# A two-layer transformer with state scan and experts on one core: q and k split into bf16 parts in PSUM, residual sums and C columns on other engines

## The diff under test

Each q and k projection stays in its PSUM bank until all three bf16 parts are made. ScalarE reads the bank, adds the bias and writes a part; TensorE then adds minus that part into the same bank, by a matmul with a negated identity; this is done for part 0 and part 1, and part 2 is the third reading. The scale of q goes into the weights once. Before, ScalarE wrote an f32 copy, and VectorE and GpSimd made the parts. For the 16 attention outputs and 8 scan outputs, ScalarE writes the scaled projection from PSUM to one buffer, and GpSimd adds it to the residual; before, VectorE did both at once. The copy of the C columns goes from VectorE to ScalarE and becomes a step of its own. The four matmuls of a convolution projection are two steps of the plan, two matmuls in each. A bank in use for q or k, or for such a projection, is out of the ring meanwhile. The slots for attention weights go from 10 to 9.

```diff
-WORK = dict(pe_max=45, pe_sc=30, pe_ht=45, pe_av=200, pe_qk=95, pe_val=95, pe_mrow=45, pe_dn=95, pe_wo=190, pe_bx=350, pe_dbc=180, pe_dt=95,
-            pe_yt=45, pe_so=190, pe_lnc=95, pe_lnv=95, dve_max=62, dve_scan=113, dve_y=40, dve_ha=70, dve_hs=70, dve_yd=70, dve_qk=50,
-            dve_lno=70, dve_lns=40, dve_bc=20, act_exp=55, act_da=61, act_y=80, pool_dbx=125, pool_sel=40, act_silu=240)
+WORK = dict(pe_max=45, pe_sc=30, pe_ht=45, pe_av=200, pe_qk=45, pe_val=95, pe_mrow=45, pe_dn=95, pe_wo=190, pe_bx=170, pe_dbc=180, pe_dt=95,
+            pe_yt=45, pe_so=190, pe_lnc=95, pe_lnv=95, dve_max=62, dve_scan=113, dve_y=40, pool_h=125, dve_yd=70, act_qk=62,
+            dve_lno=70, dve_lns=40, act_bc=20, act_exp=55, act_da=61, act_y=80, pool_dbx=125, pool_sel=40, act_silu=240)
...
+    def busy(self, engine, work):
+        self.load[engine] = max(self.load[engine], self.now) + work
...
-NPT = 10
+NPT = 9
...
     def project(b):
         for i in range(2):
             k = take()
-            it = step("qk0", b=b, i=i, bank=k, free=free.get(f"b{k}"), ready=r_n[b], qf=free.get("qf"), part=free.get("part"))
-            it["m"], it["q"], it["h"] = up("pe_qk"), up("act_qf"), up("dve_qk")
-            free[f"b{k}"] = it["q"]
-            h1 = it["h"]
-            yield
-            it = step("qk1", b=b, i=i, h1=h1, part=free.get("part"))
-            it["m1"], it["h2"] = up("dve_qk"), up("dve_qk")
-            h2 = it["h2"]
-            yield
-            it = step("qk2", b=b, i=i, h2=h2, part=free.get("part"), pd=free.get(f"pd{b % 2}"))
-            it["h3"] = free["qf"] = up("pool_qk")
-            it["d"] = free["part"] = r_parts[b] = up(f"parts_{b % 2}", 16)
-            yield
+            ring.remove(k)
+            last = free.get(f"b{k}"), r_n[b]
+            for c in range(3):
+                it = step("qk", b=b, i=i, c=c, bank=k, ready=last, part=free.get("part"), pd=free.get(f"pd{b % 2}"))
+                it["m"] = up("pe_qk")
+                it["x"] = last = up("act_qk")
+                if c == 2:
+                    it["d"] = free["part"] = r_parts[b] = up(f"parts_{b % 2}", 16)
+                    free[f"b{k}"] = last
+                    ring.append(k)
+                yield
 
...
-        if g == 1:
-            it["ha"] = up("pool_ha")
-        it["x"] = h_last[b] = free[f"b{k}"] = up("dve_ha")
+        it["hd"] = free.get("hd")
+        it["x"] = free[f"b{k}"] = up("act_hd")
+        it["y"] = free["hd"] = h_last[b] = up("pool_h")
 
...
             k = take()
-            it = step("bx", b=b, h=h, bank=k, free=free.get(f"b{k}"), ready=r_n[b], xc_free=free.get(f"xc{s}"))
+            ring.remove(k)
+            step("bx0", b=b, h=h, bank=k, free=free.get(f"b{k}"), ready=r_n[b])
+            p.busy("pe", 170)
+            yield
+            it = step("bx1", b=b, h=h, bank=k, xc_free=free.get(f"xc{s}"))
             it["m"] = up("pe_bx")
             it["c"] = free[f"b{k}"] = cv = up("act_bx")
+            ring.append(k)
             yield
...
     def steps_of(b):
         pb = b % 2
-        k, k2 = take_two()
-        it = step("dbc", b=b, bank=k, bank2=k2, free=free.get(f"b{k}"), free2=free.get(f"b{k2}"), xc=("act_silu", 2 * b + 1),
-                  dtr_free=free.get("dtr"), bc_free=free.get(f"bc{pb}"), bd_free=free.get(f"B_d{pb}"))
-        it["m"], it["m2"] = up("pe_dbc"), up("pe_dbc")
+        k = take()
+        it = step("dbc", b=b, bank=k, free=free.get(f"b{k}"), xc=("act_silu", 2 * b + 1), dtr_free=free.get("dtr"), bd_free=free.get(f"B_d{pb}"))
+        it["m"] = up("pe_dbc")
         e1 = it["e1"] = free[f"b{k}"] = up("act_dtr")
-        e2 = it["e2"] = free[f"b{k2}"] = up("dve_bc")
         r_B = it["d"] = up(f"b_out{pb}", 16)
         yield
+        k = take()
+        it = step("bcol", b=b, bank=k, free=free.get(f"b{k}"), xc=("act_silu", 2 * b + 1), bc_free=free.get(f"bc{pb}"))
+        it["m"] = up("pe_dbc")
+        e2 = it["e2"] = free[f"b{k}"] = up("act_bc")
         yield
...
         it["m"] = free[f"zg{b % 2}"] = up("pe_so")
-        it["x"] = h_last[b] = free[f"b{k}"] = up("dve_hs")
+        it["hd"] = free.get("hd")
+        it["x"] = free[f"b{k}"] = up("act_hd")
+        it["y"] = free["hd"] = h_last[b] = up("pool_h")
         yield
...
     mixer = mamba()
     drain(project(0))
     fetch(0)
-    ring[:] = [6, 7]
+    for k in (0, 1, 2):
+        ring.remove(k)
     run_together(p.norms(first_norms([(1, 1)] + [(b, l) for l in range(2) for b in range(2, NB)])), 12, (mixer, 5, False))
-    ring[:] = [0, 1, 2, 6, 7]
+    ring.extend((0, 1, 2))
     fetch(1)
     run_together(maxima(0), 23, (chain(values_of(0), project(1)), 8, True), (mixer, OFF, False))
...
-            qf = tmp("qf", [P, T])
+            identn = tmp("identn", [P, P], BF16)
+            hd = tmp("hd", [P, T])
             part = tmp("part", [P, 3, T], BF16)
...
-                elif kind == "qk0":
-                    q.wait_ge(("pool_set", pool_set["qk3"]), it["free"], it["ready"])
-                    mm(o[:], wqk[:, it["i"], :], nT[:, it["b"], :]).then_inc(sems["pe_qk"], 1)
+                elif kind == "qk":
+                    q.wait_ge(("pool_set", pool_set["idn"]), it["ready"])
+                    if it["c"] == 0:
+                        mm(o[:], wqk[:, it["i"], :], nT[:, it["b"], :], stop=False).then_inc(sems["pe_qk"], 1)
+                    else:
+                        mm(o[:], identn[:], part[:, it["c"] - 1, :], start=False, stop=it["c"] == 2).then_inc(sems["pe_qk"], 1)
...
-                elif kind == "bx":
+                elif kind == "bx0":
                     h, b = it["h"], it["b"]
                     q.wait_ge(("dve_tap", 2), it["ready"], it["free"])
                     mm(o[:], wtap[:, h, 3, :], nT[:, b, :], stop=False)
                     mm(o[:, 1:T], wtap[:, h, 2, :], nT[:, b, 0:T - 1], start=False, stop=False)
+                elif kind == "bx1":
+                    h, b = it["h"], it["b"]
                     mm(o[:, 2:T], wtap[:, h, 1, :], nT[:, b, 0:T - 2], start=False, stop=False)
...
-                    q.wait_ge(it["free2"])
+                elif kind == "bcol":
+                    xs = xc[:, it["b"] % 2]
+                    q.wait_ge(("ld_ssm", 80), it["xc"], it["free"])
                     for j in range(4):
                         for h in range(2):
-                            x = mm(bank[it["bank2"]][:, 16 * j:16 * j + 16], xs[:, h, P * j:P * j + P], wxp[:, h, 24:40], start=(h == 0), stop=(h == 1))
+                            x = mm(o[:, 16 * j:16 * j + 16], xs[:, h, P * j:P * j + P], wxp[:, h, 24:40], start=(h == 0), stop=(h == 1))
                     x.then_inc(sems["pe_dbc"], 1)
...
-                elif kind == "qk0":
-                    q.wait_ge(it["q"], it["part"])
-                    engine.tensor_copy(part[:, 0, :], qf[:]).then_inc(sems["dve_qk"], 1)
-                elif kind == "qk1":
-                    q.wait_ge(it["h1"])
-                    engine.tensor_tensor(qf[:], qf[:], part[:, 0, :], ALU.subtract).then_inc(sems["dve_qk"], 1)
-                    q.wait_ge(it["m1"], it["part"])
-                    engine.tensor_copy(part[:, 1, :], qf[:]).then_inc(sems["dve_qk"], 1)
...
                                          ALU.max).then_inc(sems["dve_max"], 1)
-                elif kind == "wo":
-                    q.wait_ge(it["m"], it.get("ha", it["h"]), ("dve_set", dve_set["av3"]))
-                    stt(hT[:, it["b"], :], o[:], avec[:, 0:1], hT[:, it["b"], :], ALU.mult, ALU.add).then_inc(sems["dve_ha"], 1)
...
-                elif kind == "dbc":
-                    q.wait_ge(it["m2"], it["bc_free"])
-                    engine.tensor_copy(bc[:, it["b"] % 2].rearrange("p a b -> p (a b)"), bank[it["bank2"]][:, 0:64]).then_inc(sems["dve_bc"], 1)
...
-                elif kind == "so":
-                    q.wait_ge(it["m"], it["h"], ("dve_set", dve_set["om1"]))
-                    stt(hT[:, it["b"], :], o[:], avec[:, 1:2], hT[:, it["b"], :], ALU.mult, ALU.add).then_inc(sems["dve_hs"], 1)
...
-                elif kind == "qk0":
-                    q.wait_ge(("dve_set", dve_set["qbs"]), it["m"], it["qf"])
-                    engine.activation(qf[:], o[:], ACT.Identity, scale=QS if it["i"] == 0 else 1.0,
-                                      bias=qbs[:, 0:1] if it["i"] == 0 else col("k_b")).then_inc(sems["act_qf"], 1)
+                elif kind == "qk":
+                    q.wait_ge(("dve_set", dve_set["qbs"]), it["m"], it["part"])
+                    engine.activation(part[:, it["c"], :], o[:], ACT.Identity,
+                                      bias=qbs[:, 0:1] if it["i"] == 0 else col("k_b")).then_inc(sems["act_qk"], 1)
...
+                elif kind == "bcol":
+                    q.wait_ge(it["m"], it["bc_free"])
+                    engine.activation(bc[:, it["b"] % 2].rearrange("p a b -> p (a b)"), o[:, 0:64], ACT.Copy).then_inc(sems["act_bc"], 1)
+                elif kind == "wo":
```

(29 more changed lines are left out.)

## What the kernel has to compute

```python
def _L0_attn_ref(x, ...):
    xn = _ln(x, ln1_w, ln1_b)
    q = (xn @ q_w + q_b).reshape(B, L, H, hd)
    k = (xn @ k_w + k_b).reshape(B, L, H, hd)
    v = (xn @ v_w + v_b).reshape(B, L, H, hd)
    scores = jnp.einsum('bqhd,bkhd->bhqk', q, k) * hd ** (-0.5)
    scores = jnp.where(causal[None, None], scores, -jnp.inf)
    attn = jax.nn.softmax(scores, axis=-1)
    attn_out = jnp.einsum('bhqk,bkhd->bqhd', attn, v).reshape(B, L, Dm) @ o_w + o_b
    xz = xn @ in_proj_w
    x_ssm, z = (xz[..., :Di], xz[..., Di:])
    x_c = sum((xp[:, j:j + L, :] * conv_w[:, j] for j in range(K))) + conv_b
    x_c = jax.nn.silu(x_c)
    x_dbc = x_c @ x_proj_w
    dt = jax.nn.softplus(x_dbc[..., :R] @ dt_w + dt_b)
    Bm = x_dbc[..., R:R + N]
    Cm = x_dbc[..., R + N:]
    def step(h, inp):
        xt, dtt, Bt, Ct = inp
        h = jnp.exp(dtt[..., None] * A) * h + (xt * dtt)[..., None] * Bt[:, None, :]
        y = jnp.einsum('bn,bdn->bd', Ct, h)
        return (h, y)
    _, ys = jax.lax.scan(step, h0, ...)
    y = (y + x_c * D_param) * jax.nn.silu(z)
    ssm_out = y @ ssm_out_w
    x = x + alpha * attn_out + (1.0 - alpha) * ssm_out
    ...
```

## Baseline

| | |
|---|---|
| time, median of 3 runs (lowest to highest) | 1723.49 us (1720.03 to 1725.16) |
| the profiled execution, its own time | 1718.54 us |
| its span in the trace | 1716.3 us |
| TensorE busy | 1425.8 us, 83% of the span |
| VectorE busy | 1336.1 us, 78% |
| ScalarE busy | 1063.5 us, 62% |
| GpSimd busy | 848.3 us, 49% |

### Profiler output for the unedited kernel

How to read it: one execution, slowest core, us unless ns; L and a number is a source line. 1 busy time by engine, 2 the same in 40 slices (tenths; PEclk the granted TensorE clock), 3 DMA queues, 4 the chain that set the end, 5 groups by cost and what they waited for, 6 DMA issues and landing times. The chain is left out here.

```text
span 1716.3 us, 22019 instructions
## 1 busy us (share of the span) xinstructions
PE 1425.8 (83%) x7164; PEld 895.0 (52%) x7196; DVE 1336.1 (78%) x2025; ACT 1063.5 (62%) x1776; POOL 848.3 (49%) x866
## 2 busy tenths in 40 slices
PE   4777787887878788797777788799999999968787
PEld 3334444444444344444433655588787777725663
DVE  2359989999898999989961867787677777757856
ACT  2565667586756658576646665687877878722017
POOL 3254768676675777767733312112222222338843
PEclk9878999999999999999989899899999999968889
DMA  3112212222121222212101210011111111000001
GB/s 87 52 48 75 69 59 79 62 70 84 32 88 57 77 70 81 68 42 82 57 1 37 68 53 25 28 38 47 36 47 43 44 46 41 32 0 1 0 1 49
DMA packets 61654, 84.72 MB, mean 49 GB/s; under 512 B 6588, under 2 KB 32038, under 8 KB 61542
## 3 DMA queue, kind: packets, MB, share of 16 engines
q1 hardware_dynamic: 61442, 83.30, 15.5%
q10 hardware_dynamic: 100, 0.03, 0.0%
HBM read 74.38 MB, written 8.78 MB: 48 GB/s over the span
## 5 line engine op out<-in xcount | busy, mean ns | idle before, releaser
L1743 POOL TENSOR_TENSOR dBx<-dtx,Bb 128x512 f32<-128x512 f32 x256 | 320.7, 1275 | 11.4 <-DMA Bb<-b_dram 9.0
L1350 DVE TENSOR_TENSOR hl<-lsq,hh 128x512 fp32r<-128x512 f32 x320 | 260.0, 822 | 84.4 <-ACT hh L1627 76.7
L1317 DVE TENSOR_TENSOR_SCAN hy<-bank,dBx 128x512 f32<-128x512 f32 x256 | 297.9, 1204 | 4.8 <-POOL dBx L1743 4.8
L1035 PE MATMUL bank<-QK 127*128 127x384 bf16 (+6 forms) x992 | 226.1, 309 | 86.6 <-DVE Mx L1301 62.8
L1624 ACT ACTIVATE lsq<-bank,vcol 128x512 f32<-128x512 f32 x320 | 219.5, 693 | 105.2 <-DVE hl L1350 62.7
L1564 ACT ACTIVATE PT<-bank 128x512 f32<-128x512 f32 x320 | 184.5, 595 | 110.9 <-PE bank L1035 66.9
L1762 POOL TENSOR_TENSOR stage<-stage,lrs 128x512 f32<-128x512 f32 x64 | 93.0, 1453 | 309.8 <-DVE lrs L1430 309.8
L1301 DVE TENSOR_REDUCE Mx<-bank 128x1 f32<-128x384 f32 (+3 forms) x352 | 214.0, 627 | 16.4 <-PE bank L1035 16.0
L1035 PE MATMUL bank<-x,we1h 128*128 128x512 f32 x640 | 210.8, 411 | 18.3 <-ACT hh L1627 9.8
L1611 ACT ACTIVATE bank<-dtv,alog 128x512 f32<-128x512 f32 x256 | 171.5, 692 | 80.5 <-DVE hy L1317 79.5
L1723 POOL TENSOR_SCALAR_AFFINE_SELECT PT<-PT 128x256 f32<-128x256 f32 (+1 forms) x320 | 118.4, 378 | 201.4 <-ACT PT L1564 201.0
(11 more groups left out here) (255 smaller groups left out, 2436.8 us busy)
## 6 DMA issues: line engine op xcount, KB each, us to landing
Bb<-b_dram SPq DMA_DIRECT2D x128, 256.0 KB, 3.8
stage<-w_rows SPq DMA_DIRECT2D x64, 256.0 KB, 3.1
parts<-part SPq DMA_DIRECT2D x16, 384.0 KB, 2.8
QK<-parts SPq DMA_DIRECT2D x64, 96.0 KB
QK<-parts SPq DMA_DIRECT2D x64, 64.0 KB
stage<-in_L_ffn_We_dram SPq DMA_DIRECT2D x16, 256.0 KB, 3.5
hy<-in_L_attn_x_dram SPq DMA_DIRECT2D x8, 256.0 KB, 5.7
QK<-parts SPq DMA_DIRECT2D x64, 32.0 KB
```

The source lines that it names most:

```text
L1035: return engine.matmul(o, l, r, start=start, stop=stop, tile_position=pos, skip_group_check=True)
L1317: engine.tensor_tensor_scan(hst[:, 2 * (g % 3) + h, :], bank[4 + h][:], dBx[:, g % 4, h, :], 0.0, ALU.mult, ALU.add).then_inc(sems["dve_sc ...
L1350: engine.tensor_tensor(hl[:, sl, :], full[:, f, :], hh[:, sl, :].bitcast(F32), ALU.subtract).then_inc(sems["dve_hl"], 1)
L1743: engine.tensor_tensor(dBx[:, sl, h], dtx[:, b % 2, h], Bb[:, sl], ALU.mult).then_inc(sems["pool_dbx"], 1)
```

## On the chip

New time over old: 0.983, so faster.

The changed kernel took 1692.36 us (median of 4 runs, 1688.19 to 1695.03), against 1721.76 us for the kernel before (median of 4 runs, 1718.16 to 1725.16). The ratio is 0.983, with a 95% interval of 0.981 to 0.985: 29 us or 1.7% faster, where 50 us had been forecast. The profiled execution of the changed kernel took 1693.45 us, and its span is 1691.7 us.

What follows compares the result with a forecast made beforehand. The prediction took VectorE to bound the first stage: 49 us of work and 33 us of waits leave it, about 32 us return as new waits, leaving a 50 us gain. It forecast 1673 us, between 1648 and 1702 us.

Steps and rivals of the forecast that it cites:

- the largest item: First stage: casts and subtractions of q and k parts leave VectorE, 12.7 + 12.2 + 7.9 us busy, with waits before them.
- VectorE is the limit, so what leaves it leaves the time: Attention and scan stage, about 90 to 900 us: VectorE, busy 734.5 of 810 us, limits; up to 82 us could go.
- 49 us of busy time and 33 us of waits: First stage, VectorE: q and k casts, subtractions and 22 residual sums leave, 49.1 us busy; 32.7 us idle before them.
- a held bank: First stage: four banks instead of five while one is held, among the causes of about 32 us given back.
- The give-back: First stage, before VectorE's maxima: TensorE's load and order, fewer banks and a lost slot return about 32 us as waits.
- the one for q and k: First stage: in-order TensorE waits for ScalarE twice within each q or k; part of the 32 us, no separate size.
- the saturated stage: Attention and state scan together, about 90 to 900 us: all removed work lies there; behind 900 us nothing changes.
- The way to the other side: TensorE's in-order waits at three steps of 16 q and k parts delay scans 2 us each, 96 us: 1737 us; slower 0.05.

## Afterwards

### Why the prediction was right in direction, and its gain too large

**The main cause.** The change gained 29 us (1721.76 to 1692.36 us), and it did so only with the convolution projections as two steps of the plan. With everything else of the change kept and only these four matmuls put back into one step, the kernel took 1721.07 us, no faster than the kernel before beside it (1718.55). With only this cut made in the kernel before it took 1700.67 us, 18 of the 29 us, while VectorE kept all its instructions. The second contributor is the move of the residual sums off VectorE: with them put back, the changed kernel took 1713.10 us; alone in the kernel before, this move was not tried. The move of the q and k parts, the largest item, gained nothing: alone in the kernel before it gave 1729.53 us, and taken back out of the changed kernel 1687.07 us. What the copy of the C columns and the lost slot of attention weights are worth was not tried. The direction came out right by luck in so far as most of the gain came from a part of the change for which the forecast had no term.

**"VectorE is the limit, so what leaves it leaves the time" was wrong.** The forecast took 49 us of busy time and 33 us of waits as freed, because VectorE was busy for 734.5 of 810 us. VectorE was the busiest engine, but it takes its row maxima straight from the banks that TensorE fills in a fixed order, and TensorE itself was 81% busy. With the projections in one step and the rest changed, VectorE was only 439.4 us busy from 300 to 800 us, against 464.0 in the kernel before, and both kernels took about the same time. Even the waits before the moved instructions did not hang on who does them: the cut alone took the 17.6 us before the first cast of q and k down to 2.5, and the wait before the copy of the C columns rose from 4.8 to 17.3. The Trainium skill, Perfetto Trace Analysis, section Identifying the Most-Contended Engine, says to take the engine with the highest occupancy as the bottleneck and to work on it first; in this case that reading picks VectorE, and the runs bear it out only in part: the residual sums taken off it were worth 21 us, the q and k parts nothing, and an edit that touched no VectorE instruction gave 18 us.

**The long projections had no price in the forecast.** It had no term for the cut; a held bank stands only among the costs. The trace of the kernel with the rest changed and the projections in one step shows what VectorE lost: it was idle for 89.3 us between the first and the last maximum, against 67.1 in the changed kernel. One place is plain in six sequences: the attention output (1.98 us) and a whole projection (3.59 us) stand one behind the other on TensorE, and VectorE is idle for 3.90 us before its next maximum. In the changed kernel half a projection follows instead, and the wait is 0.98 us. The Trainium skill, PSUM — Partial Sum Buffer, section Engine vs sequencer instructions, says that matmuls start and complete in program order and that the queues of the other engines are strictly first in, first out; the trace agrees, as the next score matmul starts only behind the last matmul of the projection, without a wait of its own.

**What in the cut does it.** Not the halved run alone: with the four matmuls whole in the first of the two steps the kernel took 1697.49 us, although the whole projection still stood directly behind the attention output in six sequences, with VectorE idle for 2.69 us there. Not ScalarE standing behind them alone: with all four in the second step, and the same plan, it took 1701.54 us. In both, 20 to 24 of the 29 us that lie between one step and two were still gained, so most comes from what the additional step does to the plan, and 5 to 9 us from the run's length, ScalarE's wait and, in the first, other banks. These two kernels have their steps in the order of the changed kernel's, which the kernel with one step has not; the first of them chooses other banks in over half of the steps and lost little. That speaks for the order and against the choice of banks, but an order of its own, without the additional step, was not tried, and neither was the additional step without the bank held through it; which of the waits the order removes is seen only as a sum: VectorE's idle time between the first and the last maximum was 89.3 us with one step and 75.5 and 73.5 us in these two. Moreover the shares differ by kernel: in the kernel before, whole matmuls with ScalarE one step later gave 7 us, and the cut 18. There, two fifths of the cut's gain are not waits at all: the casts and subtractions of q and k took 7 us less at their new place in the order.

**The give-back was too small.** The forecast let 32 us come back as new waits. Between the first and the last row maximum, VectorE lost 45.6 us of work, and its idle time rose from 57.8 to 67.1 us although over 30 us of waits had gone with the moved instructions; the maxima's waits grew from 16.4 to 41.1 us and the scans' from 4.8 to 19.1. The stretch became 36.3 us shorter, and this already holds the gain of the cut. The term that was most too small is the one for q and k: TensorE and ScalarE do two more matmuls and two more activations for each q or k in their own order, and with this move alone VectorE had 26.0 us less to do in that stretch and was idle for 29.1 us more.

**The start was missed.** The forecast placed the change in the saturated stage only. The first q and k projections stand alone, before any scan, and there each part is a hop from TensorE to ScalarE and back. Before, ScalarE wrote one copy and VectorE worked on while TensorE went to the norms (start us, duration, engine, instructions, idle before and releaser):

```profile
50.59 3.51 PE L1035 MATMUL bank<-nT,wqk 128*128 128x512 f32 x4 [4.04 <-POOL nT L1712]
...
52.74 0.69 ACT L1553 ACTIVATE qf<-bank,qbs 128x512 f32<-128x512 f32 x1 [3.50 <-PE bank L1035]
53.46 0.43 DVE L1292 CAST part<-qf 128x512 bf16<-128x512 f32 x1 [4.67 <-ACT qf L1553]
...
53.92 0.69 DVE L1295 TENSOR_TENSOR qf<-qf,part 128x512 f32<-128x512 f32 x1
...
54.65 0.43 DVE L1297 CAST part<-qf 128x512 bf16<-128x512 f32 x1
```

In the changed kernel TensorE waits at each part, its granted clock is 0.50 from 54 to 66 us, and the norm's VectorE instruction comes after 18.18 us of idle time:

```profile
53.00 1.96 PE L1047 MATMUL bank<-nT,wqk 128*128 128x512 f32 x2 [4.04 <-POOL nT L1728]
55.05 0.69 ACT L1555 ACTIVATE part<-bank,qbs 128x512 bf16<-128x512 f32 x1 [3.41 <-PE bank L1047]
...
55.80 0.61 PE L1047 MATMUL bank<-part,identn 128*128 128x512 bf16 x1 [0.84 <-ACT part L1555]
56.44 0.69 ACT L1555 ACTIVATE part<-bank,qbs 128x512 bf16<-128x512 f32 x1 [0.70 <-PE bank L1047]
...
69.37 0.75 DVE L1258 SCALAR_TENSOR_TENSOR nT<-bank,vcol,lrs 128x512 f32<-128x512 f32 x1 [18.18 <-ACT lrs L1552]
```

The first scan came at 124.7 us instead of 116.1. All six kernels that made q and k in PSUM had it at 122.3 to 127.0 us, and all four that did not at 113.8 to 117.3.

**The way to the other side was real for one part.** The forecast named the in-order waits of TensorE at the q and k parts as the way to become slower, at 96 us. Alone, that part cost 11 us, nearly all of it at the start (first scan 10.9 us later), not 2 us at each of 48 steps.

### What to carry to other kernels

The busiest engine of a stage need not be its limit when two engines at 80% and 93% hand work to each other in fixed orders: work taken off it can come back as waits. An additional step in such an order shifts all steps behind it, and here nothing of the gain was left without it; so try such a step by itself. Price each part of a bundle by putting it alone into the old kernel and by taking it alone out of the new one; here the largest part by moved work was worth nothing, and the smallest edit carried most of the gain. A chain of short hops between engines that hides in a busy stage is paid in full where it stands alone, at the start.

### What the runs showed that was not expected

- VectorE's small casts were not of one price. In the kernel before, the first cast of a part took 904 ns in the mean over 14; its 16 executions ran from 426 to 1390 ns. In the kernel before with only the projections cut, which changes no VectorE instruction, the same 14 took 553 ns in the mean. All casts and subtractions of q and k together fell from 32.8 to 25.7 us, at another place in the order. The cause of the longer casts was not measured. The Trainium skill, SBUF — State Buffer, section SBUF: two separate sides, describes a port pair that VectorE in a 2-port mode and GpSimd hold by turns as an exclusive lock; no run here shows whether that is it.
- TensorE's clock differed between kernels of the same work. From 300 to 800 us the mean granted clock was 0.99 in the changed kernel and 0.96 with the projections in one step, where TensorE's matmuls had waited 56.6 us for maxima instead of 29.4 (90 to 880 and 90 to 870 us). From 50 to 90 us, where TensorE stands at every hop of the first q and k chain, it was 0.79 in the changed kernel and 0.87 before; from 54 to 66 us it is at the lower level, 1.2 GHz (0.50), and two f32 matmuls of 512 columns took 1.92 us there that took 1.02 at 67 us. Of the ten runs with the projections in one step, the eight with a mean clock of 0.921 to 0.929 took 1720.40 to 1722.89 us, and the two at 0.934 and 0.937 took 1714.41 and 1715.57; the changed kernel at 0.933 and 0.934 took 1693.45 and 1695.03. So some 6 us of the difference went with the clock, and some 20 us did not.
